# The first half's key and value weights of the first block, loaded by ScalarE's queue

### What does this kernel compute?

```python
# first block
xn = _group_norm(x, gn_w, gn_b)                      # 32 groups of 8 channels
qkv = jnp.einsum('oc,bchw->bohw', qkv_w, xn)
qkv = qkv.reshape(b, 3, heads, d, n)
q, k, v = (qkv[:, 0], qkv[:, 1], qkv[:, 2])
k = jax.nn.softmax(k, axis=-1)
att = jnp.einsum('bhdn,bhen->bhde', k, v)
out = jnp.einsum('bhde,bhdn->bhen', att, q)
...
x = x + ATT_NUM * proj
# second block
...
return x + group_norm(out, gn2_w, gn2_b)
```

### Which lines change?

The transfer of the first half of `w0` (256 KB) leaves SyncE's queue, where it stood third, after the two chunks of the first half of x and ahead of those of the second. ScalarE issues it instead, right after the vectors. The transfer of the second half of `w0` stays where it was, and no arithmetic changes.

```diff
             for c in range(CH):
                 for j in range(NJ):
                     sp.dma_start(xs[:, c, chunk(j)], x[c, :, chunk(j)]).then_inc(x_loaded[c][j], 16)
-                sp.dma_start(w0[:, c, :], w0_kv[:, c, :]).then_inc(w0_loaded[c], 16)
+                if c == 1:
+                    sp.dma_start(w0[:, c, :], w0_kv[:, c, :]).then_inc(w0_loaded[c], 16)
             sp.dma_start(w0q[:, :, :], w0_q).then_inc(w0q_loaded, 16)
...
             act.dma_start(vecs[:, :, :], vectors).then_inc(vecs_loaded, 16)
+            act.dma_start(w0[:, 0, :], w0_kv[:, 0, :]).then_inc(w0_loaded[0], 16)
             for c in range(CH):
                 if c == 0:
                     for j in range(NJ):
```

### What does the profiler show before the change?

How to read it: one execution, slowest core, us unless ns; L and a number is a source line. 1 busy time by engine, 2 the same in 40 slices (tenths; PEclk the granted TensorE clock), 3 DMA queues, 4 the chain that set the end, 5 groups by cost and what they waited for, 6 DMA issues and landing times.

```text
span 76.9 us, 1619 instructions; the slowest of 8 cores (75.2 to 76.9 us)
## 1 busy us (share of the span) xinstructions
PE 63.8 (83%) x645; PEld 53.1 (69%) x645; DVE 47.4 (62%) x126; ACT 31.2 (41%) x58; POOL 22.9 (30%) x37
## 2 busy tenths in 40 slices
PE   0795999999999879999999999999998989943000
PEld 0773778987999747787887998999984548832000
DVE  0129696359942232756797275998998942997910
ACT  3422170223979100743183061399966312006800
POOL 6460251620002960000306200009883610013600
PEclk9999999999999999999999999999999999995555
DMA  0979998100000000000000000000000000000374
GB/s 7 244 102 261 285 378 289 75 0 0 9 0 0 9 0 0 0 9 0 4 0 0 0 0 0 0 0 0 9 0 4 0 9 0 0 0 0 136 267 143
DMA packets 2167, 4.30 MB, mean 56 GB/s; under 512 B 368, under 2 KB 368, under 8 KB 2160
## 3 DMA queue, kind: packets, MB, share of 16 engines
q1 hardware_dynamic: 2016, 4.20, 18.7%
q10 hardware_dynamic: 144, 0.01, 0.1%
HBM read 3.15 MB, written 1.05 MB: 55 GB/s over the span
## 4 chain that ended last, share of the span: by engine, by line
PE 70%; DVE 12%; DMA 6%; ACT 3%; issue 2%; POOL 1%; SPq 0%; DVEq 0%
PE psum L465 16%; PE psum L242 8%; PE psum L407 8%; PE psum L289 8%; DMA xs<-x 6%; DVE gn_raw L561 4%; PE psum L355 4%; PE psum L362 3%; PE psum L381 3%; PE psum L239 2%; PE psum L441 2%; PE psum L454 2%; PE psum L317 2%; PE psum L486 2%; PE psum L230 2%
## 5 line engine op out<-in xcount | busy, mean ns | idle before, releaser
L964 POOL TENSOR_TENSOR gn_rstd<-gn_var,half_neg 128x1 f32<-128x1 f32 x6 | 3.3, 552 | 24.0 <-DVE gn_var L583 24.0
L465 PE MATMUL psum<-w_hi,yn_hi 128*128 128x256 f32 x32 | 9.4, 293 | 0.0
L465 PE MATMUL psum<-w_hi,yn_lo 128*128 128x256 f32 x32 | 9.0, 282 | 0.0
L465 PE MATMUL psum<-w_lo,yn_hi 128*128 128x256 f32 x32 | 9.0, 281 | 0.0
L561 DVE BATCH_NORM_STATS2 gn_raw<-psum 128x6 f32<-128x512 f32 x8 | 5.5, 690 | 1.8 <-PE psum L407 1.0
L465 PEld LDWEIGHTS psum<-w_hi,yn_hi 128*128 128x128 f32 x32 | 6.0, 188 | 0.2
L989 POOL TENSOR_TENSOR w_lo<-w,w_hi 128x768 fp32r<-128x768 f32 x2 | 3.6, 1810 | 8.5 <-ACT w_hi L860 8.5
L465 PEld LDWEIGHTS psum<-w_lo,yn_hi 128*128 128x128 f32 x32 | 6.1, 189 | 0.0
L465 PEld LDWEIGHTS psum<-w_hi,yn_lo 128*128 128x128 f32 x32 | 6.0, 187 | 0.0
L561 DVE BATCH_NORM_STATS2 gn_raw<-xs 128x6 f32<-128x512 f32 x4 | 2.7, 688 | 5.0 <-DMA xs<-x 5.0
L1003 POOL TENSOR_TENSOR k<-k_exp,k_rsum 128x256 f32<-128x256 f32 (+1 forms) x6 | 4.9, 818 | 2.6 <-DVE k_rsum L760 2.5
(11 more groups left out here) (136 smaller groups left out, 174.6 us busy)
## 6 DMA issues: line engine op xcount, KB each, us to landing
xs<-x SPq DMA_DIRECT2D x4, 256.0 KB, 5.6
out<-result SPq DMA_DIRECT2D x4, 256.0 KB, 2.8
w<-w_qkv SPq DMA_DIRECT2D x1, 768.0 KB, 9.2
w<-w_kv SPq DMA_DIRECT2D x2, 256.0 KB, 6.8
w0q<-w_q SPq DMA_DIRECT2D x1, 256.0 KB, 7.5
p<-w_proj SPq DMA_DIRECT2D x1, 256.0 KB, 7.5
wo<-w_out SPq DMA_DIRECT2D x1, 256.0 KB, 8.9
vecs<-vectors ACTq DMA_DIRECT2D x1, 8.0 KB, 2.9
```

The source lines that it names most:

```text
L465: mm = pe.matmul(kv_bank(g, t), lhsT=y_part[:, c, tile(t)], rhs=w_part[:, c, g * KV:(g + 1) * KV], start=c == 0 and t % 2 == 0 and y_part ...
L964: pool.tensor_tensor(gn_rstd[:, s, c:c + 1], gn_var[:, s, c:c + 1], half_neg[:, :], ALU.pow).then_inc(gn_rstd_ready[s][c], 1)
```

### What were the times without the change?

| what | value |
|---|---|
| time, median of 3 runs | 79.01 us |
| the profiled execution's own time | 78.58 us |
| span of its slowest core | 76.9 us |
| spans of all cores | 75.2 to 76.9 us |
| PE busy | 63.8 us (83%) |
| DVE busy | 47.4 us (62%) |
| ACT busy | 31.2 us (41%) |
| POOL busy | 22.9 us (30%) |
| read from HBM | 3.15 MB |

### What happened to the run time?

Change in run time: +3.6%.

The kernel with the change takes 81.87 us (median of 6 runs, 81.48 to 82.16), the kernel before 78.96 us in the same comparison: a ratio of 1.0359, with a 95% interval of 1.0328 to 1.0391. It is slower by 2.9 us.

What follows compares the result with a forecast made beforehand. The prediction took the kernel to be bound, where the change acts, by the arrival of the first half's second chunk of x. It summed 79.01 + 0.4 us of contention = 79.4 us, with a range of 78.6 to 80.0 us.

Steps and rivals of the forecast that it cites:

- Slower: Outcome for the whole kernel's time, given a chance of 0.52, against 0.30 for the same and 0.18 for faster.
- The chunk bounds the start, and its delay is carried to the end: At the start, the first half's second chunk of x binds for 4.42 us; its delay carries in full to the end.
- The two transfers share the DMA engines, and the chunk comes later: Behind the vectors, ScalarE's weights and SyncE's binding chunk, 256 KB each, are issued about together and share the DMA engines.
- The price is at most 256 KB at 326 GB/s, 0.80 us, and likely half, 0.4 us: At the binding chunk, weights going wholly ahead of its last packets add 0.80 us; half, 0.4 us, was expected.
- the term of the sum: The 0.4 us for contention at the binding chunk, added to 79.01 us to give 79.4 us.
- The weights may fill the lull, at no cost: If the weights fill the stretch from 4.20 to 4.80 us, where only 7 GB/s are moved, the time rises by nothing.
- The lull may go away because SyncE's queue is one transfer shorter: Strongest way to faster: the chunk lands sooner, the group average gains up to 0.88 us, giving 78.1 us; faster 0.18.
- The weights are not on the path, so an earlier landing buys nothing: At VectorE's first use of the weights, 8.63 us, GpSimd's power releases it, not a transfer; earlier landing gains nothing.
- ScalarE's added issue is hidden, and the second half's earlier place does not matter: ScalarE's 0.42 us issue hides in its 1.06 us wait; the second half of x is first used behind the weights.

### Why was the prediction right in direction and wrong in size?

Slower was forecast as the likeliest outcome, with 79.4 us in a range of 78.6 to 80.0 us; 81.87 us were measured. The main cause of the measured outcome: the weights that ScalarE issues are in flight at the same time as the first half's second chunk of x, and the chunk lands 5.1 to 7.9 us after its issue in place of 3.0 to 4.6 us. Everything up to the first real product hangs on that chunk. An extra load of 256 KB on ScalarE's queue, with SyncE's queue as before, delayed the chunk by itself (landing 4.4 to 7.0 us, 81.12 us against 78.83 us). So it did with x as its source (4.8 to 6.3 us, 80.87 us against 78.77 us), though two cores then also waited for the weights. The same weights put ahead of the chunk on SyncE's own queue did it as well (81.98 us). With the weights issued only after the chunk had landed, the chunk was back at 3.0 to 5.0 us, though that kernel took 85.5 us because the weights came late.

- *The chunk bounds the start, and its delay is carried to the end.* Right for the slowest core, on which it was read. Between the slowest cores of the two profiled executions the chunk's piece of the chain grew by 3.49 us and the span by 3.4 us.
- *The two transfers share the DMA engines, and the chunk comes later.* Later it came, on all eight cores. That the sharing of the engines is the way is shown in part: from 3.0 to 3.5 us SyncE's queue moved 0.01 to 0.11 MB in place of 0.13 to 0.19 MB, and on core 7 ScalarE's packets held the engines for 65.3% of their time meanwhile, but on four cores they held them for 2.2 to 6.7%.
- *The price is at most 256 KB at 326 GB/s, 0.80 us, and likely half, 0.4 us.* Wrong, and this is the step that failed: the term of the sum was mis-sized. Between the slowest cores it measured 3.49 us in place of the 0.4 us that was added and the 0.80 us that was held to be the most. By core the chunk came later by 0.7 to 4.8 us, and the kernel took 2.9 us more. The rate was taken from the stretch in which the engines run full, but what is displaced does not move in that stretch: on core 7 it was left for the lull, with 44 to 79 GB/s, and for what follows it. The trace of the kernel before already had a better price, the landing of the weights as third transfer in order: 6.5 us after their issue on the slowest core and 4.8 to 6.9 us over all cores. With the weights put ahead of the chunk, so that the chunk itself was third, it took 3.9 to 7.2 us.
- *The weights may fill the lull, at no cost.* Wrong. The stretch was taken for one that could be filled because only 7 GB/s were moved in it, but slow packets held engines there: on core 0 before, seven packets of about 1.7 us each from 4.0 to 4.5 us. Two cores came nearest to filling it, with 406 and 303 GB/s from 4.0 to 4.5 us after the change, and the chunk still landed 0.7 and 2.1 us later on them.
- *The lull may go away because SyncE's queue is one transfer shorter.* It did not. With all of SyncE's later loads held back until the chunk had landed, the chunk still took 5.5 us or more on five of eight cores.
- *The weights are not on the path, so an earlier landing buys nothing.* Wrong as a statement on the kernel, read from one core. Six of eight cores waited 1.04 to 1.90 us for the weights before, and the two that did not were those with the latest chunk. By luck it changed no sign here, since after the change all eight wait for the chunk instead. But it hid that the order before was a balance: with the weights put fifth on SyncE's queue the chunk was as early as before (3.1 to 4.7 us) and the kernel took 81.58 us, because all cores then waited for the weights.
- *ScalarE's added issue is hidden, and the second half's earlier place does not matter.* Right. The issue took 0.45 us, and ScalarE still waited for the first chunk of x behind it (0.74 us on core 7). With the second half of x moved up and the weights behind it on SyncE's queue, the chunk landed at 3.1 to 4.7 us.

By 9.1 us SyncE's queue had moved 1.11 MB on core 7 after the change, over twice the 0.52 MB of the two chunks, and the second chunk landed only then: packets of later transfers had been moved while some of this one were still missing. The Trainium skill, in "DMA: Bandwidth & Descriptors", section "Why a DMA increments its semaphore by 16 and not by 1", says that a transfer runs on up to 16 engines that finish independently, and that only the full count means that all data has landed. The trace fits this, but it does not name the engine of a packet, so that one engine lagged is not shown.

Three things stay open: what the slow packets of the lull wait for, how the added load slows the chunk on the cores where ScalarE's packets take little of the engines' time, and why ScalarE's load costs 3.6% with the weights moved and 2.4 to 2.5% as an extra one.

### What carries over to other kernels?

A queue of another engine was not another path to memory here: a load of 256 KB issued there made the transfer in flight land 1 to 5 us later on most cores. So put on it only what may pass the transfer that binds, and time the binding transfer's landing, not the bytes. Price a displaced packet by the landing of the next transfer in order, and not by the rate of the full stretch; and before you call a stretch with few GB/s empty, look at how long its packets hold the engines. When the end is set by the slowest of several cores, read the wait in question on all of them before calling a transfer off the path.

### What did the runs show of the hardware that was not expected?

At the start of the kernel before, the cores move about half a megabyte at 265 to 386 GB/s (from 3.0 to 3.5 us) and then slow down: from 4.0 to 4.5 us five of them move 0 to 29 GB/s and three 111 to 135 GB/s. In that lull single packets of 2 KB last 1 to 2 us, where most take 0.08 us. In this kernel a transfer of 256 KB of x landed in 3.0 to 4.6 us as the second in order, and the weights in 4.8 to 6.9 us as the third. Holding back all that stood behind the third brought it to 3.6 to 5.2 us, not to the second's time. And a load of 256 KB issued once the bulk loads stood in SyncE's queue took 8.0 to 9.4 us, although its own queue was empty.
